# Eight cores, a fused four-block network: zero products on TensorE in four stretches, and six small products moved

## The diff under test

Only TensorE's list changes. Zero products are added: one more ahead of the first table, two more behind the first group statistics, three more ahead of the first Mamba, four ahead of the first subtraction, one and two inside it, 3 and 6 in the first scan, 1 and 9 in the second, 5 and 2 in the MLP. `combine_pe` goes from behind the wait for the second drive and the spread of C's group 1 to ahead of that wait. A wait for the copy with dt's bias (`v`) is added, since the new products write dt's bank.

```diff
@@ subtract_b_pe
                           skip_group_check=True).then_inc(m["high_ps"], 1)
+            keep_warm(pe, MAMBA_BANK["dt"], 1)
             for h in range(HALVES):
                 pe.wait_ge(m["second"], h + 1)
...
+            keep_warm(pe, MAMBA_BANK["dt"], 2)
@@ mamba_scan_pe
             pe.wait_ge(m["sz"], nth(s, "sz", 1))
-            if s == 0:
+            pe.wait_ge(m["v"], nth(s, "v", 1))
+            if s == 0:
+                keep_warm(pe, MAMBA_BANK["dt"], 4)
                 subtract_b_pe(pe)
...
             pe.matmul(bank(MAMBA_BANK["y"]), diag_D[s][:], u[:], start=True, stop=False)
+            keep_warm(pe, MAMBA_BANK["dt"], 3 if s == 0 else 1)
             if s == 0:
                 pe.wait_ge(m["c_third"], 1)
             spread_group(pe, s, 1, 0, C_BANK[0])
             pe.wait_ge(m["driven"], nth(s, "driven", 1))
             spread_group(pe, s, 0, 2, B_BANK[2])
+            keep_warm(pe, MAMBA_BANK["dt"], 6 if s == 0 else 9)
+            if s == 0:
+                combine_pe(pe)
             pe.wait_ge(m["driven"], nth(s, "driven", 2))
             spread_group(pe, s, 1, 1, C_BANK[1])
-            if s == 0:
-                combine_pe(pe)
@@ tail_pe
             pe.matmul(bank(1, 64), W["mean16"], sq[:], start=True, stop=True).then_inc(LN["b"]["var"], 1)
+            keep_warm(pe, 5, 5)
             pe.wait_ge(LN["b"]["norm"], 1)
             for k in range(2):
                 pe.matmul(bank(2 + k), W[("fc1a", "fc1b")[k]], norm[:], start=True, stop=True).then_inc(fc1_ps, 1)
+            keep_warm(pe, 5, 2)
@@ block.tensor
-            keep_warm(pe, 5, 6)
+            keep_warm(pe, 5, 7)
             pe.wait_ge(loaded["first"], 16)
             group_pairs_pe(pe, 0)
-            keep_warm(pe, 5, 3)
+            keep_warm(pe, 5, 5)
...
-            keep_warm(pe, 5, 4)
+            keep_warm(pe, 5, 7)
             mamba_in_pe(pe, 0)
```

## What the kernel has to compute

```python
x = x + L0(_gn(x))    # layernorm, mamba on 16-channel chunks, layernorm, fc1-GELU-fc2, 1x1 conv, SiLU
x = x + L1(_gn(x))    # qkv, depthwise 3x3, 8 heads, entropy -> ratio -> keep the top k scores, softmax, proj
x = x + L2(_gn(x))    # mamba on 64 channels, d_inner 128, 16 states
x = x + L3(_gn(x))    # wavelet mean -> two small matmuls -> sigmoid gate
# both mambas:
u  = silu(causal_conv4(W_in_x @ x));  z = W_in_z @ x
dt = softplus(W_dt @ (W_x_dt @ u) + b_dt);  B, C = W_x_B @ u, W_x_C @ u
h[t] = exp(dt[t] * A) * h[t-1] + dt[t] * B[t] * u[t]
y[t] = sum_n h[t, n] * C[t, n] + D * u[t];   out = W_out @ (y * silu(z))
```

## Baseline

| | before |
|---|---|
| device time, median of 3 runs | 159.4 us (159.38 to 160.01) |
| the profiled execution | 159.27 us |
| span of its cores | 154.1 to 157.3 us |
| mean granted TensorE clock of its cores | 0.802 to 0.847 |
| PE busy | 122.4 us (78%), 465 matmuls |
| DVE busy | 105.5 us (67%) |
| ACT busy | 77.5 us (49%) |
| POOL busy | 36.2 us (23%) |
| zero products, line 375 | 53, 19.8 us, 532 ns each |

### One profiled run, no edit

The page is one execution under the profiler, slowest core; times in us unless marked ns, Lnnn a source line. Parts: engine busy times, 40 slices in busy tenths (PEclk is TensorE's granted clock), DMA queues, the critical chain, the costliest instruction groups (busy, mean ns, idle before and its releaser), DMA issues.

```text
span 156.9 us, 1628 instructions; the slowest of 8 cores (154.1 to 157.3 us)
## 1 busy us (share of the span) xinstructions
PE 122.4 (78%) x465; PEld 69.7 (44%) x465; DVE 105.5 (67%) x289; ACT 77.5 (49%) x177; POOL 36.2 (23%) x60
## 2 busy tenths in 40 slices
PE   6898964399977987976996598999989762798620
PEld 1315722287834246841222187345553441576400
DVE  2420388997846224899969999689515399999551
ACT  3053839607017713899999951322420589370000
POOL 1144000607999650000019000000001002350010
PEclk9999999556996599996559555599999969569996
DMA  4995000000000000000000000000000000000000
GB/s 122 235 310 145 0 0 0 4 0 0 2 0 2 0 2 0 0 0 0 4 0 0 0 2 0 0 2 2 4 0 0 0 0 0 0 0 0 0 0 17
DMA packets 761, 3.35 MB, mean 21 GB/s; under 512 B 112, under 2 KB 176, under 8 KB 624
## 3 DMA queue, kind: packets, MB, share of 16 engines
q1 hardware_dynamic: 752, 3.25, 7.6%
HBM read 3.19 MB, written 0.07 MB: 21 GB/s over the span
## 4 chain that ended last, share of the span: by engine, by line
PE 48%; DVE 23%; issue 14%; ACT 7%; POOL 2%; DMA 2%; DVEq 2%; POOLq 0%; ACTq 0%
PE psum L594 5%; PE psum L444 5%; PE psum L539 5%; PE psum L375 3%; DVE top L996 3%; DVE read_all L1031 3%; DVE state_all L952 3%; PE psum L549 3%; PE psum L530 3%; PE psum L585 3%; PE psum L432 2%; ACT decay L733 2%; PE psum L525 2%; PE psum L392 2%; DMA table_first<-in_first 2%
## 5 line engine op out<-in xcount | busy, mean ns | idle before, releaser
L952 DVE TENSOR_TENSOR_SCAN state_all<-decay,state_all 128x1024 f32<-128x1024 f32 x8 | 21.1, 2633 | 0.6 <-ACT decay L733 0.4
L375 PE MATMUL psum<-zeros 128*128 128x512 bf16 x53 | 19.8, 532 | 1.2 <-DVE zeros L1125 1.2
L444 PE MATMUL psum<-read_all,table_mid 128*128 128x256 f32 x64 | 18.0, 430 | 1.7 <-DVE read_all L959 1.7
L782 ACT ACTIVATE above<-attn,neg_top 128x256 bf16<-128x256 f32 x42 | 18.5, 508 | 0.0
L549 PE MATMUL psum<-above,push 128*128 128x256 bf16 x42 | 13.0, 348 | 5.7 <-ACT above L782 4.9
L280 POOL TENSOR_TENSOR state_all<-dtu,b_copy 128x1024 f32<-128x1024 f32 x4 | 9.5, 2386 | 32.4 <-ACT b_copy L738 32.4
L996 DVE MAX8 top<-psum 128x8 f32<-128x256 f32 x42 | 15.2, 422 | 1.7 <-PE psum L549 1.7
L444 PEld LDWEIGHTS psum<-read_all,table_mid 128*128 128x128 f32 x64 | 13.4, 222 | 4.4 <-DVE read_all L959 2.5
L274 POOL TENSOR_TENSOR gn_rs<-gn_var,neg_half 64x1 f32<-64x1 f32 x4 | 2.2, 553 | 52.8 <-DVE gn_var L885 52.8
L733 ACT ACTIVATE decay<-minus_dt,rate 128x255 f32<-128x255 f32 x32 | 13.5, 497 | 0.5 <-DVE minus_dt L933 0.5
L433 PE MATMUL psum<-split,sel 128*128 128x256 bf16 x32 | 6.8, 378 | 5.8 <-DVE state_all L946 3.9
(11 more groups left out here) (240 smaller groups left out, 217.1 us busy)
## 6 DMA issues: line engine op xcount, KB each, us to landing
table_late<-in_late SPq DMA_DIRECT2D x1, 1216.0 KB, 11.3
table_mid<-in_mid SPq DMA_DIRECT2D x1, 749.5 KB, 7.2
table_early<-in_early SPq DMA_DIRECT2D x1, 457.0 KB, 4.6
rows<-in_rows SPq DMA_DIRECT2D x1, 352.0 KB, 12.1
rows<-in_rows SPq DMA_DIRECT2D x1, 208.0 KB, 12.2
table_first<-in_first SPq DMA_DIRECT2D x1, 128.5 KB, 2.7
out<-out_sb SPq DMA_DIRECT2D x1, 64.0 KB, 2.0
```

What stands on the lines that cost most here:

```text
L375: pe.matmul(bank(k, P, 512), zeros[:, 0:P], zeros[:], start=True, stop=True)
L444: ins = pe.matmul(bank(MAMBA_BANK["y"]), W["ident"], read[g][:, j, :], start=False, stop=(g == NCH - 1 and j == PER - 1))
L782: act.activation(above[:, n % RING, :], attn[:, t, :], ACT.Relu, bias=neg_top[:, 1 + r, t:t + 1]).then_inc(AT["above"], 1)
L952: dve.tensor_tensor_scan(flat, decay[g][:].rearrange("p j t -> p (j t)"), flat, 0.0, ALU.mult, ALU.add).then_inc(m["scanned"], 1)
```

## On the chip

The kernel now needs 2.5% less time.

The change makes the kernel faster: 155.51 us in the median of four runs (155.48 to 155.60) against 159.66 us (159.38 to 160.01), a ratio of 0.975 with a 95% interval of 0.972 to 0.978. The spans of the cores go from 154.1 to 157.3 us to 150.9 to 153.7 us, their mean granted clocks from 0.80 to 0.85 to 0.86 to 0.90.

A forecast was written before the change was run, and what follows sets the result against it. TensorE at half clock after waits was taken to be on the path. Gains summed to 5.0 us on core 5, 2.7 us with a warm front; as the slowest core decides, 3.6 us was taken: 155.8 us, range 153.8 to 158.2 us.

The forecast's parts named there:

- Front: Up to the first subtraction: starts near 17.0 us not 18.44, gaining 1.4 us on core 5; about 0.9 us lost if warm.
- The price of the four products ahead of the first subtraction: Four new products behind the wait for the selection matrix take about 0.9 us at full clock, a loss on warm-front cores.
- First scan: Six zero products and combined weights fill TensorE's 3.13 us idle before the spread; VectorE's scans set the end; gain 2.1 us.
- the earlier drive of GpSimd: In the first scan, the spread of B's last group comes 3 us earlier, and GpSimd's last drive with it.
- MLP: In the MLP, four TensorE passes of 1.97 us go at full clock; gain 1.0 us.
- Second scan: In the second scan, nine products cover half of a similar wait, and nothing covers the later one; gain 0.5 us.
- The way to the other side: Added products don't hold the front's clock, costing 2 to 3 us; half-speed stretches move into attention: 160.5 us; slower 0.05.

## Review

### Why the prediction came out right, and where it missed

The forecast was 155.8 us (153.8 to 158.2), and the kernel took 155.5 us. The main cause is the one that it named: **TensorE's clock is no longer granted at half speed (1.2 GHz) in long stretches of the front, the first scan and the MLP, because zero products and some real ones fill its waits there.** Between 21 us and the end of the MLP each core spent 14 to 21 us at half speed before; after, six of eight spent none there and two spent 3.4 us. Every core had a half-speed stretch in the MLP that began between 45.3 and 48.6 us; after, none had. The MLP went from 12.0 to 10.4 us in the mean of the cores, and the front from 22.4 to 21.1 us. With the MLP's products alone the MLP took 10.4 us, and with the front's products alone the front took 21.1 us. With all zero products, but the combined weights in their old place, the kernel went from 159.6 to 156.3 us, where the whole change reached 155.5 us. The Trainium skill says in "TensorE: Matmul & The Clock Gate", section "What's actually happening", that the throttled state is the default and activity releases it. The traces agree in part: the product of xhat, near 6.6 us, took 1.11 us on four cores before and 0.64 us on all eight after, with three more zero products ahead of it. On core 7 before, though, the products stayed at half speed to 14 us, while TensorE was busy for 2.53 of the 3.00 us from 6 to 9 us and for 2.78 of those from 12 to 15 us.

Term by term, in means of the cores:

- **Front: a gain of 1.4 us on one kind of core and a loss of 0.9 us on the other. Wrong in its second half.** On core 5, whose clock fell at 7.6 us before, the gain was 1.7 us: the first subtraction that splits B into its parts starts at 16.75 us, where 17.0 was forecast, as GpSimd's casts for the selection matrix end 0.3 us earlier. The second half took the page's core, core 7, for one whose front had run at full clock, as the page's clock line shows 9 for the first 27 us. The durations of the products say otherwise. This is the timeline of TensorE on core 7 of the kernel before:

```profile
6.62 1.11 PE L606 MATMUL psum<-xhat,table_first 64*64 64x256 f32 x2 [0.47 <-DVE xhat L889]
...
12.22 2.05 PE L392 MATMUL psum<-xs,wconv 128*128 128x256 f32 x4 [0.66 <-DVE xs L1142]
```

and of core 2, whose front was at full clock:

```profile
6.46 0.64 PE L606 MATMUL psum<-xhat,table_first 64*64 64x256 f32 x2 [1.11 <-DVE xhat L889]
...
10.80 1.10 PE L392 MATMUL psum<-xs,wconv 128*128 128x256 f32 x4 [1.56 <-DVE xs L1142]
```

  2.05 us is half speed. Yet the windows of core 7 before have 1.00 as the granted clock of the same stretch:

```profile
6.00:9.00 3.00, 2.53 (x6) 0.70 (x6) 0.94 (x3) 0.38 (x1) 0.12 (x1) 1.00 0.97 285
...
12.00:15.00 3.00, 2.78 (x6) 1.68 (x6) 0.17 (x1) 1.09 (x3) 1.19 (x6) 1.00 0.66 173
```

  Its first record of a granted clock comes at 20.7 us, and what lies ahead of that is drawn as full. Half of the cores (1, 3, 6 and 7) ran their front at half speed, and the front of core 7 went from 23.6 to 21.7 us. Only core 2 lost, and by 0.45 us, since GpSimd's casts ended 0.4 us earlier there. Over all profiles the fronts without the products took 23.0 us (three kernels) and those with them 21.1 us (five). The price of the four products ahead of the first subtraction was right: on core 2, whose front was at full clock before, the time from the end of these casts to the step product dtu (dt times u) went from 3.79 to 4.65 us, and the whole change without these four has 3.78 us there. That kernel (155.74 us) was not faster in the end; more of its cores fell to half speed later, and its casts started later.
- **First scan: a gain of 2.1 us. Mis-sized: it was 0.5 us.** Three things were off. Core 5, from whose rows it came, had the longest scan of the eight (22.1 us; three had 20.8), as it was still at half speed when the sums piled up; on it the gain was 1.6 us. Behind VectorE's last read the last passes still take 1.5 us before y can start, which the forecast left out when it let VectorE's scans set the end. And the earlier drive of GpSimd, which the forecast named as a gain, now meets a scan: it begins 8.7 us after dtu on seven cores instead of 12.6 to 13.4 us, 4 us earlier where 3 were forecast. On core 5 that removed the 1.15 us for which VectorE waited for C and made the third scan 0.85 us longer (3.13 against 2.28 us). With the drive cut into four instructions, the scan was held up by 0.59 us only. The Trainium skill has this as a rule ("SBUF — State Buffer", section "Who interferes with whom"): a VectorE instruction with two inputs from SBUF and a GpSimd instruction that reads SBUF contend for a shared pair of ports, and the contention is an exclusive lock. The rows agree: the scan is longer by nearly all that is left of the drive, and the reads, with one input from PSUM, stay at 1.22 us beside the same drive.
- **MLP: a gain of 1.0 us, from four passes of 1.97 us that go at full clock. Mis-sized, and for another reason: it was 1.6 us.** The four passes did shrink, to 1.08 us on core 5, but they run beside a table load of ScalarE (1.28 us), which the forecast left out. Their result kept ScalarE waiting for only 0.33 us on core 5 and 0.18 us on the others, and core 5's MLP gained 0.5 us (10.8 to 10.4 us). Core 5's half-speed stretch was short, 48.6 to 52.0 us. On the seven others it began earlier and ran for 6.8 us, to 52 to 55 us, and they gained 1.7 to 2.0 us at two other places: the products of `norm` took 2.07 us instead of 1.13 us, ahead of ScalarE's GELU and its table load, and the six old zero products ahead of the group statistics held these up. Timeline of core 7 before:

```profile
48.17 2.07 PE L513 MATMUL psum<-norm,table_mid 64*128 64x256 f32 x4 [1.52 <-DVE norm L1151]
...
50.78 1.28 ACT L801 ACT_TABLE_LOAD   x1
...
52.08 2.74 PE L375 MATMUL psum<-zeros 128*128 128x512 bf16 x6
52.24 0.56 ACT L804 ACTIVATE silu_y<-psum,bn_shift,bn_scale 64x256 f32<-64x256 f32 x1 [0.18 <-PE psum L516]
...
53.74 0.17 DVE L874 BATCH_NORM_AGGREGATE gn_mv<-gn_st 64x2 f32<-64x6 f32 x1
...
54.75 0.32 PE L381 MATMUL psum<-gn_mv,table_first 64*64 64x2 f32 x2
```

  The statistics were ready at 53.91 us and their product started at 54.75 us. After the change that wait is gone on all cores: in the chain of waits of core 5 the product follows at once.

```profile
48.90 0.18 DVE gn_mv L882
49.08 0.04 issue
49.12 0.27 PE psum L381 x2
```

- **Second scan: 0.5 us, since nine products cover half of a wait and nothing covers the later one. Right in size:** 20.5 to 20.0 us. The kernels with its ten products took 19.8 to 20.2 us for it, those without 20.4 to 20.6 us. The forecast did not say where the gain arises, and it is again the meeting of GpSimd and VectorE. Eight products of the spread took 1.05 us instead of 1.89 us on core 7, at full clock instead of half, and the last drive starts 0.8 us earlier. So less of it is left when the third scan comes, which takes 3.27 us instead of 4.11 us on every core. Timeline of core 7 before, then after:

```profile
137.62 2.35 POOL L280 TENSOR_TENSOR state_all<-dtu,b_copy 128x1024 f32<-128x1024 f32 x1 [2.92 <-ACT b_copy L738]
...
138.02 4.10 DVE L952 TENSOR_TENSOR_SCAN state_all<-decay,state_all 128x1024 f32<-128x1024 f32 x1
```

```profile
133.67 2.35 POOL L280 TENSOR_TENSOR state_all<-dtu,b_copy 128x1024 f32<-128x1024 f32 x1 [2.08 <-ACT b_copy L746]
...
134.91 3.26 DVE L960 TENSOR_TENSOR_SCAN state_all<-decay,state_all 128x1024 f32<-128x1024 f32 x1
```

  Some 0.4 of these 0.8 us is lost again: on six cores VectorE now waits 2.0 to 2.3 us for the last passes ahead of y, where it was 1.5 us on seven cores before. That is the later wait that nothing covers.
- **The way to the other side, that the added products don't hold the clock in the front, did not come about,** and the attention took 71.5 us in the mean before and after; though the products are no guarantee: of the 40 cores in the five profiles that had them in the front, three still had the 1.11 us product, of the 24 without them 18.

So the cause was forecast, but the total was right in part by luck, because misses cancel: the first scan gave 1.6 us less than said, the MLP 0.6 us more, and the front of a slow core like core 7 gave 2.0 us where a loss of 0.9 was put down for it.

What ends the front now is another thing. The chain of waits of core 5 after has this in it (start, duration, work):

```profile
2.41 11.39 DMA table_late<-in_late
13.86 1.97 POOL sel L313 x8
15.87 1.04 PE psum L375 x4
```

The landing of the late table and eight casts on GpSimd stand on the path, where before TensorE's products did. The start of these casts differed by up to 1.4 us between the cores after (13.8 to 15.2 us), and dtu followed it.

### What to carry to other kernels

Where TensorE waits for other engines in a chain of short steps, look for its half-speed stretches and price them by the same product at both levels; filling the wait ahead of a stretch can be worth more than the filler costs, and needed work moved there does the same without added products. Before a product at full clock is counted as a gain, look at what runs beside it: the four passes of the MLP were mostly hidden behind a table load. Put the filler where the engine waits anyway: four products behind the wait that ends last cost their whole 0.9 us. Read all cores before a stretch is priced, and give a stage the gain of its mean and of its slowest core, not that of the core in view.

### What the runs showed of the hardware

- The granted clock of a trace is no reading ahead of its first record: cores 1, 3, 6 and 7 before print 1.00 in the first 19 us while their products take the durations of half speed (1.11 and 2.05 us on core 7). Durations of known products are the check.
- The same kernel starts on some cores at half speed and on others at full: four, seven and seven of eight cores in three profiled executions whose fronts issue the same products.
- A scan of VectorE that starts while GpSimd's product of two SBUF tiles is under way is longer by what is left of that product, less 0.13 us: 3.13 us where 0.98 us were left, 3.26 us for 1.11, 4.10 us for 1.95, 4.24 us for 2.09, and 2.28 us alone. The other way round GpSimd's product was 3.10 us instead of 2.36 us when it started 0.95 us before the end of a scan.
- The attention took one of two lengths from the padded image to the first masked scores, with few cores between: 45.6 us on core 2 after, whose clock was back at full for 6.8 us between two half-speed stretches, and 46.9 us on core 7 after, with one stretch of 27.3 us. That the place of these stretches makes the difference is likely, but no run here changes it alone. One core in eight had the longer one before and after, five with the MLP's products alone. This is as much as some parts of the change are worth, and it blurs device times of single parts by several tenths of a microsecond.
